# The edge stage of a graph network kernel, as a lagged pipeline over a ring of 16 tiles

**Profile.** The page is one execution under the profiler, slowest core; times in us unless marked ns, Lnnn a source line. Parts: engine busy times, 40 slices in busy tenths (PEclk is TensorE's granted clock), DMA queues, the critical chain, the costliest instruction groups (busy, mean ns, idle before and its releaser), DMA issues. The chain is left out here.

```text
span 3439.4 us, 69533 instructions
## 1 busy us (share of the span) xinstructions
PE 2561.1 (74%) x12330; PEld 1921.6 (56%) x12331; DVE 2534.6 (74%) x6400; ACT 2210.5 (64%) x4900; POOL 2356.5 (69%) x2336
## 2 busy tenths in 40 slices
PE   6165767777787777777777778788777778777776
PEld 4132446555566556555655666566565656555655
DVE  4366587777777778777777777778777777777756
ACT  1134367777677677776766767677677677767754
POOL 3433077777777777777777777777777777777753
PEclk9577889999999999999999989999999899999988
DMA  9546367777676677776666767777667677767754
GB/s 296 123 113 170 122 190 198 201 202 199 194 198 196 196 194 201 199 197 197 195 193 186 199 196 196 195 199 206 185 192 200 185 199 196 198 194 200 196 141 128
DMA packets 275540, 650.37 MB, mean 189 GB/s; under 512 B 49030, under 2 KB 88434, under 8 KB 275504
## 3 DMA queue, kind: packets, MB, share of 16 engines
q0 software_dynamic: 152832, 461.34, 49.2%
q1 hardware_dynamic: 114400, 178.01, 17.0%
q10 hardware_dynamic: 8272, 10.70, 1.0%
HBM read 590.56 MB, written 59.30 MB: 189 GB/s over the span
## 5 line engine op out<-in xcount | busy, mean ns | idle before, releaser
L917 POOL DMA_INDIRECT e_kv<-kv_tab,e_idx x1608 | 1886.8, 1173 | 682.4 <-issue 660.7
L1154 DVE TENSOR_TENSOR e_gated<-e_kv,e_gates 128x1024 f32<-128x1024 f32 x802 | 983.2, 1226 | 554.9 <-DMA e_kv<-kv_tab,e_idx 436.2
L1082 ACT ACTIVATE e_gates<-e_gate_ps 128x512 f32<-128x512 f32 x1600 | 907.5, 592 | 183.7 <-PE e_gate_ps L1013 78.9
L1012 PE MATMUL e_gate_ps<-wd_hi_lo,e_high 128*128 128x512 f32 x1602 | 730.5, 456 | 197.0 <-issue 173.4
L989 PE MATMUL e_sum_ps<-e_gated,e_weighed_hot 128*128 128x256 f32 x3216 | 792.0, 391 | 4.5 <-ACT e_weighed_hot L1077 4.5
L989 PEld LDWEIGHTS e_sum_ps<-e_gated,e_weighed_hot 128*128 128x128 f32 x3216 | 637.4, 198 | 116.6 <-ACT e_weighed_hot L1077 4.9
L1013 PE MATMUL e_gate_ps<-wd_bias,e_low 128*128 128x512 f32 x1602 | 675.4, 422 | 0.0
L1077 ACT ACTIVATE e_weighed_hot<-e_hot,e_attn 128x128 f32<-128x128 bf16 x1608 | 551.1, 393 | 178.9 <-DVE e_attn L1174 123.8
L1166 DVE CUSTOM_DVE_ANT_0 e_gated<-e_gated,e_q_ps 128x256 f32<-128x256 f32 x1606 | 605.2, 413 | 22.3 <-PE e_q_ps L1025 5.6
L1024 PE MATMUL e_q_ps<-e_q_win,e_hot_t 128*128 128x256 f32 x1600 | 483.5, 322 | 158.0 <-issue 94.6
L1024 PEld LDWEIGHTS e_q_ps<-e_q_win,e_hot_t 128*128 128x128 f32 x1600 | 327.6, 205 | 348.4 <-issue 199.6
(11 more groups left out here) (144 smaller groups left out, 1720.1 us busy)
## 6 DMA issues: line engine op xcount, KB each, us to landing
e_attr<-edge_attr_t_dram SPq DMA_DIRECT2D x802, 128.0 KB
e_kv<-kv_tab,e_idx POOLq DMA_INDIRECT x1608
e_q_win<-q_tab SPq DMA_DIRECT2D x100, 256.0 KB
sum_tab<-e_sums POOLq DMA_DIRECT2D x102, 128.0 KB
q_tab<-l_q_out SPq DMA_DIRECT2D x50, 256.0 KB, 3.5
kv_tab<-l_kv_out SPq DMA_DIRECT2D x50, 256.0 KB, 3.7
xt_tab<-xt_out SPq DMA_DIRECT2D x50, 132.0 KB, 3.5
sum_tab<-zeros SPq DMA_DIRECT2D x5, 1280.0 KB
```

The costliest lines, as they stand in the source:

```text
L917: pool.indirect_dma_start(kv[:, k, :], None, kv_tab, bass.IndirectOffsetOnAxis(ap=idx[:, k:k + 1], axis=0)).then_inc(kv_landed[k], 16)
L1012: nc.tensor.matmul(gate_ps[k % 2][:], high[:, g, cols], wd_hi_lo[:], start=True, stop=False)
L1082: nc.scalar.activation(gates[:, k, :], gate_ps[k % 2][:], ACT.Silu).then_inc(gate_ready[k], 1)
L1154: nc.vector.tensor_tensor(gated[:, 1 - half if k >= G else half, k:k + 2, :], kv[:, k:k + 2, :], gates[:, k:k + 2, :], ALU.mult).then_inc( ...
```

**Timings so far.**

| | busy us | share of the span |
|---|---|---|
| TensorE, matmuls | 2561.1 | 74% |
| TensorE, weight loads | 1921.6 | 56% |
| VectorE | 2534.6 | 74% |
| ScalarE | 2210.5 | 64% |
| GpSimd | 2356.5 | 69% |
| span of the profiled execution | 3439.4 | |

**Task.**

```python
q, k, v = x_norm @ Wq.T + bq, x_norm @ Wk.T + bk, x_norm @ Wv.T + bv
dk = silu(edge_attr @ Wdk.T + bdk)          # edge_attr: 200000 x 64
dv = silu(edge_attr @ Wdv.T + bdv)
attn = sum(q[dst] * k[src] * dk, axis=1)
attn = silu(attn) * cosine_cutoff(edge_weight)
msg = v[src] * dv * attn[:, None]
agg = segment_sum(msg, dst, num_segments=6250)
out = x + agg @ Wo.T + bo
```

**Change tried.** The two turns of 8 tiles become four groups of 4 tiles, and every buffer that the gathers, the one-hot matrices and the products use becomes a ring of 16 tiles. In iteration c an engine works on a group that lies 0, 1, 2, 3 or 4 groups back, according to the step. ScalarE's silu reads and writes the gates in place in PSUM, for two tiles at once, and VectorE's product reads them from there. The host lays out edges by tile and attributes by group, so that the copies that split the attributes read them in order. One-hot matrices are made by a comparison with a scalar for each tile, from an iota in bf16. SyncE loads the indices of the gathers, 8 tiles at a time. The accumulating DMA is gone: SyncE loads the prior sums of the window, TensorE adds them into PSUM by a product with the identity, and SyncE stores the result.

The lines that are removed are those of the function shown above; of the new ones the core is:

```diff
-        iota = keep("iota", [P, P], F32)
+        iota = keep("iota", [P, P], BF16)
...
+        attr = sb("attr", [P, GROUPS, SPAN], F32)
         high = sb("high", [P, 2, SPAN], F32R)
         low = sb("low", [P, 2, SPAN], F32R)
+        idx = sb("idx", [P, BLOCK_TILES], I32)
+        kv = sb("kv", [P, BLOCK_TILES, 2 * H], F32)
         q_win = sb("q_win", [P, 2 * H], F32R)
         place = sb("place", [P, BLOCK_TILES], F32)
+        hot = sb("hot", [P, BLOCK_TILES, P], BF16)
+        hot_t = sb("hot_t", [P, 2, G, P], F32R)
+        weighed_hot = sb("weighed_hot", [P, 2, G, P], F32)
+        gated = sb("gated", [P, BLOCK_TILES, 2 * H], F32)
+        dot = sb("dot", [P, BLOCK_TILES], F32)
+        silu_dot = sb("silu_dot", [P, BLOCK_TILES], F32)
+        cut_now = sb("cut_now", [P, BLOCK_TILES], F32)
+        attn = sb("attn", [P, BLOCK_TILES], F32)
...
+        prior = sb("prior", [P, H], F32)
+        gate_ps = psum("gate_ps", [P, G, 2 * H], F32)
+        q_ps = psum("q_ps", [P, G, H], F32)
+        hot_ps = psum("hot_ps", [P, 2 * G, P], BF16)
+        sum_ps = psum("sum_ps", [P, 2 * H], F32)
...
+                def load_attr(c, t):
                     sp.wait_ge(go, 1)
+                    sp.wait_ge(low_ready[c], visit.prev)
+                    part = attr_groups[bass.ds(t * (GROUPS * R) + c * R, R), :]
+                    sp.dma_start(attr[0:R, c, :], part).then_inc(attr_landed[c], 16)
+                    sp.dma_start(attr[R:P, c, :], part).then_inc(attr_landed[c], 16)
+                def load_idx(half, t):
+                    sp.wait_ge(go, 1)
+                    sp.wait_ge(gated_ready[2 * half + 1][1], visit.prev)
+                    sp.dma_start(idx[:, half * HALF:(half + 1) * HALF],
+                                 src_tiles[:, bass.ds(t * BLOCK_TILES + half * HALF, HALF)]).then_inc(idx_landed[half], 16)
+                def rows_of(register):
+                    row = nc.s_assert_within(sp.snap(register), 0, NP - P,
+                                             skip_runtime_bounds_check_because="it is a window's first row")
+                    return sum_tab[bass.ds(row, P), :]
+                def store_sums(taken, register):
+                    sp.wait_ge(go, 1)
+                    sp.wait_ge(sums_ready, taken)
+                    sp.dma_start(rows_of(register), sums[:]).then_inc(stored, 16)
+                def load_prior(register):
+                    sp.wait_ge(go, 1)
+                    sp.wait_ge(stored, visit.now16)
+                    sp.dma_start(prior[:], rows_of(register)).then_inc(prior_landed, 16)
+                sp.wait_ge(pool_ready, 1)
+                sp.wait_ge(dve_ready, 1)
                 with sp.Fori(0, BLOCKS) as t:
                     n = visits(sp, t)
                     node = sp.value_load(walk[0:1, 1, bass.ds(t, 1)], min_val=0, max_val=N - 1)
                     with sp.Fori(0, n) as r:
+                        load_attr(0, t)
+                        load_attr(1, t)
+                        load_idx(0, t)
+                        load_attr(2, t)
+                        load_attr(3, t)
+                        sp.wait_ge(go, 1)
+                        sp.wait_ge(q_done[GROUPS - 1][1], visit.prev)
+                        sp.dma_start(q_win[:].bitcast(F32), q_tab[bass.ds(window_row(sp, node, r), P), :]).then_inc(q_landed, 16)
+                        store_sums(visit.prev2, row_before2)
+                        load_idx(1, t)
+                        load_prior(row_before)
+                        sp.reg_mov(row_before2, row_before)
+                        sp.reg_mov(row_before, window_row(sp, node, r))
+                        visit.step()
+                store_sums(visit.prev2, row_before2)
+                load_prior(row_before)
+                store_sums(visit.prev, row_before)
+                sp.wait_ge(stored, visit.next16)
+                sp.sem_inc(all_stored, 1)
...
+                                            bass.IndirectOffsetOnAxis(ap=idx[:, k:k + 1], axis=0)).then_inc(kv_landed[k // G][k % G // 2], 16)
+                def gather_half(half):
                     pool.wait_ge(go, 1)
+                    pool.wait_ge(idx_landed[half], visit.now16)
...
                 with pool.Fori(0, BLOCKS) as t:
                     n = visits(pool, t)
+                    with pool.Fori(0, n):
+                        gather_half(0)
+                        gather_half(1)
                         visit.step()
...
+                def segment_sum(c, p):
+                    pe.wait_ge(weighed_ready[c][p], visit.prev)
+                    if c == 0 and p == 0:
+                        pe.wait_ge(sums_ready, visit.prev2)
+                    for k in (2 * p, 2 * p + 1):
+                        last = nc.tensor.matmul(sum_ps[:, 0:H], weighed_hot[:, c % 2, k, :], gated[:, c * G + k, H:2 * H],
+                                                start=(c == 0 and k == 0), stop=False)
+                    if c == GROUPS - 1 and p == 1:
+                        pe.wait_ge(prior_landed, visit.now16)
+                        last = nc.tensor.matmul(sum_ps[:, 0:H], ident[:], prior[:], start=False, stop=True)
+                    if p == 1:
+                        last.then_inc(summed[c], 1)
+                def gates(c, p):
+                    s = slot(c, 1)
+                    if p == 0:
+                        pe.wait_ge(low_ready[s], visit.of(c, 1))
+                    pe.wait_ge(gated_ready[slot(c, 2)][p], visit.of(c, 2))
+                    for k in (2 * p, 2 * p + 1):
+                        cols = slice(k * P, (k + 1) * P)
+                        nc.tensor.matmul(gate_ps[:, k, :], high[:, s % 2, cols], wd_hi_lo[:], start=True, stop=False)
+                        last = nc.tensor.matmul(gate_ps[:, k, :], low[:, s % 2, cols], wd_bias[:], start=False, stop=True)
+                    last.then_inc(gate_done[s][p], 1)
+                def turn_hot(c):
+                    pe.wait_ge(hot_ready[c], visit.cur)
+                    pe.wait_ge(hot_t_ready[slot(c, 1)], visit.of(c, 1))
+                    for k in range(G):
+                        last = nc.tensor.transpose(hot_ps[:, k, :], hot[:, c * G + k, :], ident_bf[:])
+                    last.then_inc(turned[c], 1)
+                def gather_q(c, p):
+                    s = slot(c, 1)
+                    if p == 0:
+                        pe.wait_ge(hot_t_ready[s], visit.of(c, 1))
+                        if s == 0:
+                            pe.wait_ge(q_landed, visit.now16)
+                    pe.wait_ge(dotted[slot(c, 2)][p], visit.of(c, 2))
+                    for k in (2 * p, 2 * p + 1):
+                        nc.tensor.matmul(q_ps[:, k, :], hot_t[:, s % 2, k, :], q_win[:, 0:H], start=True, stop=False)
+                        last = nc.tensor.matmul(q_ps[:, k, :], hot_t[:, s % 2, k, :], q_win[:, H:2 * H], start=False, stop=True)
+                    last.then_inc(q_done[s][p], 1)
+                pe.wait_ge(dve_ready, 1)
+                pe.wait_ge(pool_ready, 1)
                 with pe.Fori(0, BLOCKS) as t:
                     n = visits(pe, t)
                     with pe.Fori(0, n):
+                        for c in range(GROUPS):
+                            segment_sum(c, 0)
+                            gates(c, 0)
+                            segment_sum(c, 1)
+                            turn_hot(c)
+                            gates(c, 1)
+                            gather_q(c, 0)
+                            gather_q(c, 1)
                         visit.step()
+                for c in range(GROUPS):
+                    for p in range(2):
+                        segment_sum(c, p)
+                        if c == 0:
+                            gates(c, p)
+                            gather_q(c, p)
...
+                def silu_of_dot(c):
+                    s = slot(c, 3)
+                    act.wait_ge(dotted[s][1], visit.of(c, 3))
+                    nc.scalar.activation(silu_dot[:, s * G:(s + 1) * G], dot[:, s * G:(s + 1) * G], ACT.Silu).then_inc(silu_dot_ready[s], 1)
+                def round_attr(c):
+                    act.wait_ge(attr_landed[c], visit.now32)
+                    act.wait_ge(gate_done[slot(c, 2)][1], visit.of(c, 2))
+                    nc.scalar.copy(high[:, c % 2, :], attr[:, c, :]).then_inc(high_ready[c], 1)
+                def silu(c, p):
+                    s = slot(c, 1)
+                    act.wait_ge(gate_done[s][p], visit.of(c, 1))
+                    nc.scalar.activation(gate_ps[:, 2 * p:2 * p + 2, :], gate_ps[:, 2 * p:2 * p + 2, :], ACT.Silu).then_inc(silu_ready[s][p], 1)
+                def weigh(c):
+                    s = slot(c, 3)
+                    act.wait_ge(attn_ready[s], visit.of(c, 3))
+                    if c == 0:
+                        act.wait_ge(summed[GROUPS - 1], visit.prev2)
+                    else:
+                        act.wait_ge(summed[c - 1], visit.prev)
+                    for k in range(G):
```

(146 more changed lines are left out.)

356 lines of the change are left out of this document (74 added, 282 removed).

**After the run.** The kernel now needs 19.1% less time.

The changed kernel takes 2755.36 us (median of 4 runs, 2750.83 to 2759.11); the ratio to the kernel before is 0.8086, with a 95% interval of 0.8068 to 0.8103.

The account below looks back on a forecast made before the run. The prediction took the edge loop, slowed by waits, to set the time: 100 visits falling from 29.1 to 23.2 us take 590 us off 3,409, about 2,820 us, range 2,620 to 3,090; prologue and output stay.

Parts of the forecast that it names:

- No engine was full, the rest were waits, and a gather started only when its slot had been read: Edge loop before: engines 69 to 77% busy, about 22 us of a 29.1 us visit; the other 7 us wait, gathers for slots.
- Sixteen slots and the lag remove the waits: Edge loop: sixteen slots, gathers waiting once per eight tiles and a lag of one to three groups remove much of the waiting.
- Regrouped attributes cut work: Attribute split: in-order reads save 2.1 us per visit on ScalarE (1123 to 585 ns) and 1.8 us on VectorE.
- TensorE would be the fullest engine, at 23.0 us per visit, with a better clock: Edge loop after: TensorE 22.5 + 0.5 us for prior sums at clock 0.93; a better clock pays for stalls, 23.2 us taken.
- Gates in place in PSUM could serialize the pairs, 7.6 us per group: Silu in one PSUM gate set: without pair overlap, 30.4 us per visit, 3,540 us; slower overall given 0.06.
- DMA might keep gathers late: Gathers in the edge loop: a milder risk that DMA delays them, 26 us per visit, 3,100 us; no separate chance given.

**Why the prediction was right, and where its reasons were not.**

The main cause of the gain is that GpSimd, which set the pace of the edge loop before the change, got less to do. In 300 us of that loop its gathers (195.3 us), the fixed gaps before them (71.4 us), its copies of indices (27.5 us) and the accumulating stores (11.2 us) filled all the time. After the change copies and stores are gone, and the gathers are shorter, since VectorE's product reads its gates from PSUM and no longer two inputs from SBUF. With the gates put back into SBUF alone the changed kernel took 2920.6 us, with the copies of indices put back alone 2904.6 us, against 2755.4 us. Per visit of 16 tiles:

| GpSimd, us per visit | gathers | idle before gathers | copies | stores | visit |
|---|---|---|---|---|---|
| before | 18.8 | 6.9 | 2.7 | 1.1 | 28.9 |
| changed | 15.7 | 6.3 (1.7 of it waits for indices) | - | - | 21.9 |
| changed, gates in SBUF | 18.9 | 4.9 | - | - | 23.6 |
| changed, copies of indices | 15.6 | 7.0 | 1.1 | - | 23.6 |
| changed, both | 18.0 | 7.0 | 1.8 | - | 26.7 |

(Each is the group's time in the stretch of 300 us, divided by its number of gathers / 16.) When both of these were put back into the changed kernel together and nothing else was undone, it took 3252.8 us, 0.951 of the kernel before, and 75% of the gain was gone. What then still separates it from the kernel before, some 2.2 us per visit in this stretch, is by these rows the store (1.1), dearer copies (0.8) and slightly longer gathers (0.8), which overlap a little; the store was not put back alone. The reverse was not tried in full: the kernel before was never run with copies, stores and the second SBUF input all taken away, so the runs show that the gain needs the lighter stream, not that it is enough without the ring and the lag.

Point by point:

- **No engine was full, the rest were waits, and a gather started only when its slot had been read.** This step of the forecast failed. GpSimd's 70.2 us before gathers were 0.30 us between two gathers and 0.76 to 0.80 us behind each copy of indices, but for one gap of 2.0 us: none was a wait for a slot. VectorE's 50.4 us of waiting for rows was the effect of that. With the copies dropped from the kernel before, and nothing else, it took 3274.1 us, 4.1% less.
- **Sixteen slots and the lag remove the waits.** Not what made the difference in the main: with slots and lag in place and GpSimd loaded as before but for the store, VectorE again waited 57.7 us of 300 for rows. Neither the ring nor the lag was undone alone, so their own share stays open; a loop that keeps TensorE and VectorE 93% busy may well need them.
- **Regrouped attributes cut work.** The sizes nearly held: ScalarE's copy went from 1123 to 608 ns (585 forecast), VectorE's subtraction from 1062 to 678 ns (613 forecast). But edges in order alone gave the kernel before 75 us, since GpSimd stayed full, and the old order put back into the changed kernel cost some 40 us. The Trainium skill, SBUF — State Buffer, in its section Door 1: The DMA port swizzle, says that SBUF is accessed in lines of 16 bytes and that each access to a new line pays. A step of four fp32 values reaches a new line each time, and the traces agree with 1123 against 608 ns. The section also calls 4 fp32 values the distance that one can step for free; a step of just four was not free here.
- **TensorE would be the fullest engine, at 23.0 us per visit, with a better clock.** The clock rose from 0.93 to 1.00, which is the 2.4 GHz level, and TensorE was busy 278.55 us of 300, 20.4 us per visit with the added sums (22.3 us before without them). VectorE is as full, 279.4 us, and its waits for silu (15.5 us) and at the start of visits (4.3 us) make up the rest of its 300. It is the nearest to a pace setter, but not alone: with the edges in the old order it was busy 1.3 us more per visit, and the visit grew by 0.6 us. GpSimd has 1.7 us per visit to spare. The visit is 21.9 us, not 23.2; that is the term that was mis-sized, since it was taken at the clock of before. Over the whole loop a visit lost (2,865 - 2,200) / 100 = 6.65 us instead of the forecast 5.9, 75 us in 100 visits; the kernel came out 65 us under the forecast.
- **Gates in place in PSUM could serialize the pairs, 7.6 us per group.** They did not: a group of four tiles takes 21.9 / 4 = 5.5 us. (The 0.9 us that this risk took for the matmuls of a pair stands in none of the rows that it names; in the changed kernel the four matmuls take 1.2 us from the first start to the last end.) ScalarE does wait 65.1 us for the gates' products, but it is 79% busy, and VectorE's product stands idle for only 0.4 us in all. What the move to PSUM did was not forecast at all: it freed GpSimd.
- **DMA might keep gathers late.** It did not: at a share of 0.90 and 262 GB/s VectorE waited 0.4 us of 300 for rows.
- **One-hot matrices by a comparison with a scalar**, which the forecast did not price, brought nothing to speak of: 41.1 us in 13.7 visits are 3.0 us per visit, and 28.8 us in 10.4 visits before were 2.8 us.

The forecast came out right because GpSimd's old pace hid how much the others could do: whoever removes the waits, for whatever reason, gets down to the next engine's work, and that was sized well. That the change would lighten GpSimd was not part of the forecast, and in that it was lucky: the same pipeline with GpSimd's copies and the second SBUF input kept took 3252.8 us, outside its range of 2,620 to 3,090 us.

**What to carry to other kernels.**

Add up an engine's busy time and the short gaps before its instructions before calling its idle time a wait: GpSimd at 76% busy was full, as gaps of one constant length show. Where GpSimd issues gathers, let VectorE take one of its two inputs from PSUM, and leave index loads, and by the same sum stores, to another queue (the store was not tried alone). Most of the work saved on an engine that is not the pace setter turns into waiting: 2.1 us on ScalarE and 1.5 us on VectorE per visit brought 0.75 us per visit.

**What the runs showed of the hardware.**

- A gather of 128 rows of 2 KB holds GpSimd for 0.95 us, and the next one starts 0.30 us later at the earliest. With the product's gates moved between PSUM and SBUF and nothing else changed, the mean went from 0.98 to 1.18 us. In all of the 300 us stretches of the kernel before and of the changed kernel no gather took more than 1.06 us unless a VectorE instruction with two SBUF inputs overlapped it. The longer gathers all had such an instruction running 0.2 us after they began: in the kernel before 82 gathers had, at 1.39 us on average, and the other 84 took 0.97 us. The Trainium skill, SBUF — State Buffer, section Who interferes with whom, says that a VectorE instruction with two SBUF inputs contends with a GpSimd instruction that reads SBUF, since its second input comes through a read interface that both share. These runs agree, with 1.25 us beside such instructions and 0.97 us apart from them in the kernel before. The section also tells of a probe in which such an instruction did not stall a DMA; the gathers here, which find their row indices in SBUF, were stalled. Two SBUF inputs are not the only thing that holds a gather: in the changed kernel with the old order of edges, ten gathers beside no such instruction took 1.09 to 1.17 us, and each ended 0.82 to 0.84 us after one of the short comparisons that make the one-hot matrices, which was running when the gather began or just after.
- The collisions depend on how two streams fall together: without the copies of indices the same gathers took 1.33 us on average, and half of what had been saved was lost again. Of 177 gathers 107 were met by such an instruction 0.2 us after they began, against 82 of 166 before. Why they met more often was not tried.
- The granted clock was a mean of 0.93 in the stretch of the kernel before, where TensorE was 77% busy, and 1.00, the 2.4 GHz level, in that of the changed kernel, where it was 93% busy.
